# Experts by tiles of 128 rows, in one block of programs with the node stage

## The diff under test

The node stage and the expert stage share one block of programs and its PSUM banks. The places are listed in 105 tiles of 128 instead of 56 pairs; each expert's share is filled up to a multiple of 128. VectorE copies each gathered tile to a second buffer, from which TensorE transposes, so a row buffer is free after the copy. An addition waits for the addition two tiles before and, where a bit in a table says that another expert begins, for its direct neighbour; the bit comes from a register. At the start of the node stage VectorE writes 22 more small constants, and two memsets of GpSimd stand ahead of the constants' copies.

```diff
-PAIR = 2 * P
-PAIRS = ...                      # 56
+TILES_E = (ROWS * TOP + EXPERTS * (P - 1)) // P      # 105
+WORDS = 5
+BITS = TILES_E // WORDS                              # 21
...
+def experts(core, d, block, sb, banks, map_done, tables_ready):
+    AHEAD = 4
+    now = sb("e_now", [P, D], F32)
+    xnT = sb("e_xnT", [P, KC, P], F32)
+    hT = sb("e_hT", [P, HC, P], F32)
+    y = sb("e_y", [P, 3, D], F32)
+    tp, yp, hp = banks[0], banks[1], banks[2:]
...
+    def added_by(T):
+        return added[T % 2], 16 * (T // 2 + 1)
...
+        def gather(T):
+            if T >= 1:
+                pool.wait_ge(rows_in, 16 * T)
+            if T >= 2:
+                pool.wait_ge(copied, T - 1)
+            pool.indirect_dma_start(rows[:, T % 2, :], None, d["z_table"], ...).then_inc(rows_in, 16)
+
+        def add(T, marked):
+            if T >= 2:
+                pool.wait_ge(*added_by(T - 2))
+            if 1 <= T < 3:
+                pool.wait_ge(*added_by(T - 1))
+            elif T >= 3:
+                other = (marked >> (T % BITS)) & 1
+                pool.wait_ge(added[(T - 1) % 2], other * 16 + 16 * ((T - 1) // 2))
+                pool.sem_inc(clear_of_last, 1)
+                pool.wait_ge(clear_of_last, T - 2)
+            pool.wait_ge(y_done, T + 1)
+            pool.indirect_dma_start(d["out"], ..., y[:, T % 3, :], ..., compute_op=ALU.add).then_inc(added[T % 2], 16)
+
+        for T in range(1, TILES_E + AHEAD):
+            if T < TILES_E:
+                gather(T)
+            if T >= AHEAD:
+                if (T - AHEAD) % BITS == 0:
+                    word = (T - AHEAD) // BITS
+                    marked = pool.value_load(core.marks[0:1, word:word + 1], min_val=0, max_val=(1 << BITS) - 1)
+                add(T - AHEAD, marked)
...
+        def turn(T):                                  # VectorE
+            dve.wait_ge(tp_done, T + 1)
+            if T >= 1:
+                dve.wait_ge(hp_done, HC * T)
+            for k in range(KC):
+                ins = dve.tensor_scalar(xnT[:, k, :], tp[:, k * P:(k + 1) * P], ...)
+            ins.then_inc(xnT_done, 1)
+        def keep_rows(T):
+            if T >= 1:
+                dve.wait_ge(tp_done, T)
+            dve.wait_ge(rows_in, 16 * (T + 1))
+            dve.tensor_copy(now[:, :], rows[:, T % 2, :]).then_inc(copied, 1)
...
+        for T in range(TILES_E):
+            if T + 1 < TILES_E:
+                turn(T + 1)
+            e = dve.value_load(core.expert_of[0:1, T:T + 1], ...)
+            dve.wait_ge(yp_done, T + 2)
+            if T >= 3:
+                dve.wait_ge(*added_by(T - 3))
+            row = y[:, T % 3, :]
+            dve.tensor_tensor(row.unsqueeze(1), yp[:, 0:D].unsqueeze(1), core.b2[:, bass.ds(e, 1), :], ALU.add
+                              ).then_inc(yp_used, 1)
+            dve.wait_ge(yp_used, T + 2)
+            dve.tensor_scalar(row, row, places[:, T, 1:2].bitcast(F32), None, ALU.mult).then_inc(y_done, 1)
+            if T + 3 < TILES_E:
+                keep_rows(T + 3)
...
+        def turn(T):                                  # TensorE
+            need(pe, copied, T + 1)
+            need(pe, xnT_done, T)
+            for k in range(KC):
+                mm = pe.transpose(tp[:, k * P:(k + 1) * P], now[:, k * P:(k + 1) * P], core.ident[:, :])
+            mm.then_inc(tp_done, 1)
...
+            with pe.Fori(lo, hi) as T:
+                turn(T + 1)
+                for c in range(HC):
+                    for k in range(KC):
+                        mm = pe.matmul(hp[c][:, 0:P], core.w1[:, e, k, c * P:(c + 1) * P], xnT[:, k, :], ...)
+                    mm.then_inc(hp_done, 1)
+                pe.wait_ge(yp_used, T + 1)
+                for c in range(HC):
+                    if c % 2 == 0:
+                        pe.wait_ge(gelu_done, T * HC + c + 2)
+                    mm = pe.matmul(yp[:, 0:D], hT[:, c, :], core.w2[:, e, c, :], ...)
+                mm.then_inc(yp_done, 1)
...
-                dve.wait_ge(iotas, 6)
+                dve.wait_ge(made, 8)                  # six iotas and two memsets
...
+                    for j in range(BITS):
+                        dve.memset(powers[:, :, j], float(1 << j))
...
+            experts(core, d, block, sb, [o_tp[1], id_ps, yp[0], yp[1], pos_ps[1], inv_bank], map_done, tables_ready)
-def phase_experts(nc, core, d):
```

More of the change, by code:

```diff
@@ L64 @@
 TOP = 2
-PAIR = 2 * P
-PAIRS = -(-(ROWS * TOP + EXPERTS * (PAIR - 1)) // PAIR)
-PAIRS = PAIRS - 1 if ROWS * TOP + EXPERTS * (PAIR - 1) < PAIRS * PAIR else PAIRS
-PLACES = 2 * PAIRS
+TILES_E = (ROWS * TOP + EXPERTS * (P - 1)) // P
+WORDS = 5
+BITS = TILES_E // WORDS
+assert WORDS * BITS == TILES_E and BITS < 24
 NOWHERE = 1 << 20
@@ L76 @@
 LAST_OF = [sum(SIZES[:t + 1]) - 1 for t in range(len(SIZES))]
-REGION = 2 * -(-ROWS // PAIR)
-COLUMNS = (EXPERTS - 1) * REGION + 2 * (PAIRS - EXPERTS + 1)
+REGION = -(-ROWS // P)
+COLUMNS = (EXPERTS - 1) * REGION + TILES_E - EXPERTS + 1
 XSLOTS = 8
@@ L1128, in load_expert, with _ @@
     sp.dma_start(core.w2[:, e, :, :], d["W2"][e].rearrange("(c p) o -> p c o", p=P)).then_inc(core.w_in, 16)
+def experts(core, d, block, sb, banks, map_done, tables_ready):
+    AHEAD = 4
+    assert len(banks) == 2 + HC
+    places = core.places
+    rows = core.rows
+    now = sb("e_now", [P, D], F32)
[3 more added lines that the diff above has]
+    tp, yp, hp = banks[0], banks[1], banks[2:]
+    tp_done, xnT_done, hp_done, gelu_done, yp_done, y_done, yp_used, copied = (
+        core.sem("e_" + n) for n in ("tp", "xnT", "hp", "gelu", "yp", "y", "yp_used", "copied"))
+    rows_in = core.rows_in
+    added = [core.sem(f"e_added{i}") for i in range(2)]
+    clear_of_last = core.sem("e_clear_of_last")
+    def added_by(T):
+        return added[T % 2], 16 * (T // 2 + 1)
+    @block.sync
+    def _(sp):
+        for e in range(2, EXPERTS):
+            load_expert(sp, core, d, e)
+    @block.gpsimd
+    def _(pool):
+        last_node = pool.to_reg(ROWS - 1)
+        pool.wait_ge(map_done, 2)
+        def gather(T):
[3 more added lines that the diff above has]
+                pool.wait_ge(copied, T - 1)
+            pool.indirect_dma_start(rows[:, T % 2, :], None, d["z_table"],
+                                    bass.IndirectOffsetOnAxis(ap=places[:, T, 0:1], axis=0),
+                                    bounds_check=last_node, oob_is_err=False).then_inc(rows_in, 16)
+        def add(T, marked):
[9 more added lines that the diff above has]
+            pool.wait_ge(y_done, T + 1)
+            pool.indirect_dma_start(d["out"], bass.IndirectOffsetOnAxis(ap=places[:, T, 0:1], axis=0),
+                                    y[:, T % 3, :], None, bounds_check=last_node,
+                                    oob_is_err=False, compute_op=ALU.add).then_inc(added[T % 2], 16)
+        for T in range(1, TILES_E + AHEAD):
[6 more added lines that the diff above has]
+                add(T - AHEAD, marked)
+        for T in range(TILES_E - 2, TILES_E):
+            pool.wait_ge(*added_by(T))
+    @block.vector
+    def _(dve):
+        dve.sem_inc(yp_used, 1)
+        dve.wait_ge(core.b2_in, 16)
+        def turn(T):
[3 more added lines that the diff above has]
+            for k in range(KC):
+                ins = dve.tensor_scalar(xnT[:, k, :], tp[:, k * P:(k + 1) * P], core.gamma[:, k:k + 1],
+                                        core.beta[:, k:k + 1], ALU.mult, ALU.add)
+            ins.then_inc(xnT_done, 1)
[4 more added lines that the diff above has]
+            dve.tensor_copy(now[:, :], rows[:, T % 2, :]).then_inc(copied, 1)
+        keep_rows(0)
+        turn(0)
+        keep_rows(1)
+        keep_rows(2)
+        for T in range(TILES_E):
+            if T + 1 < TILES_E:
+                turn(T + 1)
+            e = dve.value_load(core.expert_of[0:1, T:T + 1], min_val=0, max_val=EXPERTS - 1)
+            dve.wait_ge(yp_done, T + 2)
+            if T >= 3:
+                dve.wait_ge(*added_by(T - 3))
+            row = y[:, T % 3, :]
+            dve.tensor_tensor(row.unsqueeze(1), yp[:, 0:D].unsqueeze(1),
+                              core.b2[:, bass.ds(e, 1), :], ALU.add).then_inc(yp_used, 1)
+            dve.wait_ge(yp_used, T + 2)
+            dve.tensor_scalar(row, row, places[:, T, 1:2].bitcast(F32), None, ALU.mult).then_inc(y_done, 1)
+            if T + 3 < TILES_E:
+                keep_rows(T + 3)
+            elif T + 3 == TILES_E:
+                dve.sem_inc(copied, 1)
+    @block.tensor
+    def _(pe):
+        pe.sem_inc(yp_done, 1)
+        pe.wait_ge(map_done, 2)
+        def turn(T):
[4 more added lines that the diff above has]
+            mm.then_inc(tp_done, 1)
+        turn(0)
+        for e in range(EXPERTS):
+            lo = pe.value_load(core.pair_bounds[0:1, e:e + 1], min_val=0, max_val=TILES_E - 1)
+            hi = pe.value_load(core.pair_bounds[0:1, e + 1:e + 2], min_val=1, max_val=TILES_E)
+            pe.wait_ge(core.w_in, 32 * (e + 1))
+            with pe.Fori(lo, hi) as T:
```

(102 more changed lines are left out.)

78 lines of the change are left out of this document (removed).

## The program it belongs to

```python
x = x + gnn(layernorm(x))                       # attention over the edges, unchanged by the change
xn = layernorm(layernorm(x)) * gamma + beta
logits = xn @ Wr + br                           # 8 experts
w = softmax(top_2(logits))
for e in range(8):
    h = gelu(xn @ W1[e] + b1[e])                # 256 -> 512
    y += (h @ W2[e] + b2[e]) * w_full[..., e]   # 512 -> 256
x = x + y
```

## Where the time went without the edit

| | |
|---|---|
| time, median of 3 | 2947.75 us (2944.94 to 2951.57) |
| profiled execution's own time | 2942.29 us |
| span of its profile | 2940.5 us |
| PE busy over the span | 2591.6 us (88%) |
| PE busy, 2600 to 2700 us | 100.00 us |
| POOL busy, 2600 to 2700 us | 73.20 us |
| DVE busy, 2600 to 2700 us | 34.96 us |
| ACT busy, 2600 to 2700 us | 25.74 us |
| granted TensorE clock, 2600 to 2900 us | 1.00 |

### One profiled run, no edit

How to read it: one execution, slowest core, us unless ns; L and a number is a source line. 1 busy time by engine, 2 the same in 40 slices (tenths; PEclk the granted TensorE clock), 3 DMA queues, 4 the chain that set the end, 5 groups by cost and what they waited for, 6 DMA issues and landing times. The chain is left out here.

```text
span 2940.5 us, 52805 instructions
## 1 busy us (share of the span) xinstructions
PE 2591.6 (88%) x12050; PEld 1992.5 (68%) x12050; DVE 2326.0 (79%) x5322; ACT 1946.8 (66%) x5970; POOL 2014.9 (69%) x2023
## 2 busy tenths in 40 slices
PE   8978999999998998999989989889898763899998
PEld 5546776766666766677766667667666542788887
DVE  7859998999999999999999999999998775233332
ACT  1148888888888888888888888888887242322222
POOL 2047777777777777777777777777777066577776
PEclk9989999999999999999999999999999876899999
DMA  5567777777777777777777777777778374544342
GB/s 177 119 195 212 213 213 211 213 212 213 213 212 214 212 212 213 212 214 213 212 213 212 212 214 212 213 213 212 213 212 185 89 157 100 141 68 67 65 66 33
DMA packets 241331, 529.27 MB, mean 180 GB/s; under 512 B 63826, under 2 KB 122052, under 8 KB 240805
## 3 DMA queue, kind: packets, MB, share of 16 engines
q0 software_dynamic: 158576, 464.36, 57.9%
q1 hardware_dynamic: 75813, 54.89, 7.3%
q10 hardware_dynamic: 6672, 6.95, 0.8%
HBM read 485.79 MB, written 43.90 MB: 180 GB/s over the span
## 5 line engine op out<-in xcount | busy, mean ns | idle before, releaser
L795 POOL DMA_INDIRECT a_kv_ring<-kv_table,a_meta x1664 | 1599.9, 961 | 621.5 <-issue 455.1
L977 PE MATMUL a_total<-a_kv_ring,a_onehot 128*128 128x264 f32 x3264 | 912.8, 403 | 137.6 <-DVE a_total L889 136.0
L951 PE MATMUL a_q_edge<-acc,a_onehotT 128*128 x3328 | 897.8, 393 | 37.9 <-DVE a_prod L811 20.9
L951 PEld LDWEIGHTS a_q_edge<-acc,a_onehotT 128*128 128x128 f32 x3328 | 589.2, 192 | 237.9 <-issue 173.7
L977 PEld LDWEIGHTS a_total<-a_kv_ring,a_onehot 128*128 128x128 f32 x3264 | 558.6, 191 | 249.4 <-DVE a_kv_ring L877 158.2
L811 DVE TENSOR_TENSOR a_prod<-a_q_edge,a_kv_ring 128x512 f32<-128x512 f32 x832 | 568.0, 683 | 184.0 <-DVE a_att L820 98.1
L1048 ACT ACTIVATE a_onehot<-iota_bf,a_meta 128x128 f32<-128x128 bf16 x1664 | 576.1, 402 | 10.7 <-DMA a_meta<-meta_table 10.7
L877 DVE TENSOR_TENSOR a_kv_ring<-a_p,a_kv_ring 128x512 f32<-128x512 f32 x832 | 564.1, 678 | 10.0 <-ACT a_p L1096 9.7
L820 DVE TENSOR_REDUCE a_att<-a_prod 128x16 f32<-128x512 f32 x832 | 558.2, 671 | 0.4
L1074 ACT COPY acc<-a_total 128x264 f32 x815 | 309.1, 379 | 345.8 <-PE a_total L977 308.8
L1058 ACT ACTIVATE a_onehot<-a_onehot,ones 128x256 f32<-128x256 f32 x832 | 434.2, 522 | 0.1
(11 more groups left out here) (286 smaller groups left out, 2205.3 us busy)
## 6 DMA issues: line engine op xcount, KB each, us to landing
a_kv_ring<-kv_table,a_meta POOLq DMA_INDIRECT x1664, 3.7
kv_table<-p_kv SPq DMA_DIRECT2D x49, 256.0 KB, 2.0
w<-in_W SPq DMA_DIRECT2D x16, 512.0 KB, 4.7
a_begins<-begins_table SPq DMA_DIRECT2D x104, 64.5 KB
n_x<-in_x SPq DMA_DIRECT2D x49, 128.0 KB
out<-acc SPq DMA_DIRECT2D x49, 128.0 KB
z_table<-n_z SPq DMA_DIRECT2D x49, 128.0 KB, 4.8
p_x_t<-in_x ACTq DMA_DIRECT2D x6, 896.0 KB, 6.7
```

The lines of the kernel that those rows point to most:

```text
L795: pool.indirect_dma_start(kv_ring[:, 2 * slot + u, :], None, d["kv_table"], bass.IndirectOffsetOnAxis(ap=meta[:, c, 2 * n + u:2 * n + u + ...
L951: mm = pe.matmul(q_edge[(c * STEPS + s) % 3][:, u * D:(u + 1) * D], onehotT[:, s % 2, u, :], core.acc[:, bass.ds(blk * W + (W + HEADS), D) ...
L977: mm = pe.matmul(total[:, 0:W], onehot[:, slot, u, :], kv_ring[:, 2 * slot + u, D - HEADS:2 * D], start=False, stop=True, skip_group_check ...
```

## Measured

The kernel needs nearly the same time, 0.36% less.

| | before | after |
|---|---|---|
| time, median of 20 | 2947.92 us (2940.34 to 2954.31) | 2938.39 us (2933.89 to 2942.47) |
| ratio | | 0.9964, 95% interval 0.9956 to 0.9972 |
| span of the profile | 2940.5 us | 2937.9 us |
| PE busy, 2600 to 2700 us | 100.00 us | 98.89 us |
| POOL busy, 2600 to 2700 us | 73.20 us | 69.46 us |

The account below looks back on a forecast made before the run. TensorE was taken to set the pace in the expert stage; -19 (tiles) + 10 (new waits) - 9 (start) - 2 (tail) + 2 (constants) = -18 us, giving 2930 us, range 2908 to 2958.

Parts of the forecast that it names:

- the padding that finer tiles leave out: Expert stage: 105 tiles take 393 us against 411.6 us for 56 pairs, 19 us less, because seven tiles of padding go.
- The tile's cost: Expert stage on TensorE: 0.22 us of transposes, 1.79 us for W1 and 1.73 us for W2, 3.74 us per tile.
- The allowance for new waits: Expert stage: 0.1 us per tile for newly exposed waits (one yp bank, one hT, the last GELU), 10 us back.
- the start: First gather to first W1 matmul: 18 us before, some 9 us expected in one block, saving 9 us.
- The strongest way to slower: GpSimd per tile: 0.9 us more on 3.3 us makes a tile 4.2 us and the kernel end near 2968 us.
- The small terms: Tail: one addition of 1.6 us dropped, 2 us less in the sum; node stage start: more constants, 2 us more.

## Looking back

### Why the prediction held, and where its steps did not

**The main cause is the padding that finer tiles leave out.** Eight experts' lists filled up to multiples of 128 rows are given 105 tiles of 128; filled up to 256 they were given 56 pairs, 112 tiles. The expert stage, from its first W1 matmul to its last matmul, fell from 412.6 to 403.7 us. With the changed kernel run on 112 tiles the stage took 430.1 us, and the kernel 2957.0 us instead of 2938.4 us: slower than the kernel before by 0.2 to 0.6%. Seven tiles at 3.77 us are 26 us, more than the whole gain of 9.5 us. At equal places the finer tiles thus cost 17.5 us: some 7 us because a tile takes 3.735 us where half a pair took 3.67 us, and some 10 us of the new waits below.

**The tile's cost was right.** The prediction put a tile at 3.74 us: W2 and transposes by halves, and W1 at 0.112 us per matmul, the step at which f32 weight loads had followed each other with matmuls too short to matter. It is 3.73 us, and eight W1 matmuls take 0.89 us. W1's 16 matmuls went from 3.46 us with 256 columns to 1.79 us with 128, so halving the columns nearly halved the time; the step of 0.112 us is the one measured with 8 columns, where the loads alone can set it. The Trainium skill, "TensorE: Matmul & The Clock Gate", section "Back-to-back issue gap", says that in a stream of weight loads and matmuls the spacing is set by both, and gives about 81 ns for 128 columns. The traces agree that the load counts, but this kernel's f32 matmuls measured 112 ns, and the measurement decides.

**The allowance for new waits was right in size by luck, and wrong in place.** Ten us were allowed as 0.1 us on each tile, for single banks and the last GELU. Most tiles wait for nothing: from 2600 to 2900 us TensorE waited 6 times, once per border between experts. Instead 12 tiles of the first expert pay 0.34 us each, 4 us, since ScalarE loads its function table (1.283 us) in every turn of that loop, and seven borders between experts pay 0.78 us each, 5.5 us. So two costs that the prediction did not name, 9.5 us together, came out near its 10 us. With one GELU ahead of the loops the table loads left them, those tiles took 3.73 us, and the stage 400.5 us. The Trainium skill, "ScalarE activation tables: per-element evaluation and per-set limits", section "Table sets in the compiler and the runtime", says that the compiler's back end places table loads per block, which fits 14 loads inside the first loop's body. The loads were in the kernel before as well, hidden under 7.35 us per pair. The borders' wait was not isolated: the profile names no releaser. That TensorE's loop bounds and its next program steps were hidden behind a longer run of queued matmuls before is only an argument.

**The step that failed is the start.** The prediction expected 9 us from joining the blocks: no pause at their border and no second gather that waits for the first transposes, and took nothing to change ahead of the first gather. From the first gather to the first W1 matmul the time did fall, from 18.0 to 11.1 us. But the first gather itself starts 4.0 to 4.6 us later behind the last scatter, so that from the last scatter to the first W1 matmul only 2.3 to 3.1 us were saved (26.4 to 24.0 us in the first pair of profiles). The pause is gone, but it had also held back the weight loads of experts 2 to 7. Now they run beside the last scatters, the list of places and the first gathers: the wait after the last scatter grew from 2.8 to 5.3 us, and the list of places took 4.7 instead of 2.7 us to land. With these loads held back until three tiles had landed the stretch took 15.7 us, 10.7 us less than in the kernel before, so the forecast's 9 us were there to be had; but 5.2 us came back in the tiles that followed, where the gathers now landed late. The Trainium skill, "DMA: Bandwidth & Descriptors", section "Issuing engines are not separate DMA queues", says that transfers started by the scalar, sync or GpSimd engine run on the same 16 DMA engines and interleave; the traces agree, with the wait after the last scatter at 2.9 us without the loads and 5.3 us with them.

**GpSimd did not become the limit.** The strongest way to slower was that shift, mask and register wait add 0.9 us to GpSimd's 3.3 us per tile. They added nothing that shows: additions that waited for nothing followed their gathers by 0.30 us, as before, in turns of 3.25 us. GpSimd is busy 69.5 of 100 us in the steady state, and TensorE stays the chain. The part of the change that keeps it so is the wait for the neighbour only where an expert begins: with that wait on every addition, tiles took 4.6 to 4.7 us and the kernel 3016.0 us.

**The small terms.** The tail gave 0.7 us, where some 2 us were expected for the dropped addition of 1.6 us: in the kernel before, the last pair's first addition had started as the last matmul ended and its second 1.85 us behind that end, and now the single one starts 1.73 us behind it. The node stage was put at 2 us more; it measured 148.5 and 152.5 us before and 150.7 to 156.8 us in six profiles of the changed kernel and its variants, which neither shows nor excludes 2 us.

### What to carry to other kernels

Finer tiles pay where padding is computed and the engine that sets the pace loses little per row, here 3.735 us against 3.67 us for 128 rows; read the step of weight loads from a place in the trace where matmuls are too short to hide it. A border between programs also paces what lies behind it: when it goes, look at which transfers now start early and whom they meet. When the time of a turn is halved, look again at everything that was hidden in the old one, such as table loads in a loop; the borders between two loops cost 0.78 us each here as well, for a reason that stays open.

### What the runs showed of the hardware

ScalarE's table load, 1.283 us, ran in every turn of a loop that uses one function only, 14 times, and a single earlier call of that function removed all of them from the loop. TensorE's granted clock in the node stage went to and fro between half and full in all eight profiles; from 2325 to 2474 us its mean was lowest, 0.72, in the two profiles with the longest stage, 154.3 and 156.8 us, and highest, 0.76, in the one with the shortest, 148.5 us. With loads of 512 KB running beside it, the wait for the last scatter of the node numbers took 5.3 to 7.7 us in five profiles; without them it took 2.8 to 3.0 us in three.
